# A three-layer graph attention kernel: sloped scores kept in SBUF, a normalisation written as sum and product, and new engine orders

### What is the reference?

```python
def _layernorm(x, axis=-1, eps=1e-05):
    m = jnp.mean(x, axis=axis, keepdims=True)
    v = jnp.var(x, axis=axis, keepdims=True)
    return (x - m) / jnp.sqrt(v + eps)

def gat_layer(x, mask, W, a_src, a_dst, bias, concat):      # layers 1 (H=4, F=128) and 2 (H=1, F=256)
    xl = (x @ W).reshape(B, N, H, F)
    asrc = jnp.einsum('bnhf,hf->bnh', xl, a_src)
    adst = jnp.einsum('bnhf,hf->bnh', xl, a_dst)
    e = jax.nn.leaky_relu(asrc[:, :, None, :] + adst[:, None, :, :], 0.2)
    e = jnp.where(mask[..., None], e, NEG_INF)
    attn = jax.nn.softmax(e, axis=1)
    out = jnp.einsum('bsdh,bshf->bdhf', attn, xl)
    ...

def _L1_gnn_ref(h, adj, W, a):                              # layer 3
    Wh = jnp.einsum('bnf,fo->bno', h, W)
    e = (Wh @ a1)[:, :, None] + (Wh @ a2)[:, None, :]
    e = jnp.where(e > 0, e, 0.2 * e)
    e = jnp.where(adj > 0, e, NEG_INF)
    attention = jax.nn.softmax(e, axis=2)
    kth = jax.lax.top_k(attention, 16)[0][:, :, -1:]
    attention = jnp.where(attention < kth, 0.0, attention)
    return jax.nn.elu(jnp.einsum('bij,bjo->bio', attention, Wh))

h = jnp.maximum(_layernorm(x), 0.0)
x = x + _L0_gnn_ref(adj, h, ...)                            # layer 1, elu, layer 2
h = jnp.maximum(_layernorm(x), 0.0)
x = x + _L1_gnn_ref(h, adj, ...)
```

### Which lines change?

Three things change. First, ScalarE's slope step of stages b and c reads the scores in PSUM and writes them to the score tiles in SBUF; VectorE then masks those tiles in place. A PSUM bank of scores is now free once ScalarE has read it, where before VectorE's last mask step freed it, and the slope step takes over the wait for the score tile's last reader. Second, VectorE writes minus the mean (less_a, less_d) beside the variance, and GpSimd's normalisation is (x + less) * scale in place of (x - mean) * scale; both have two per-row operands. Third, the ORDER lists of TensorE, VectorE, ScalarE and GpSimd and the bank numbers are drawn up anew; the number of warm-up matmuls stays (13 and 5). The weight step wa3 moves from graph 3's attention to the front of the list.

```diff
--- before.py
+++ after.py
@@ -33,70 +33,70 @@
     "pe": """
-        warmA@0 xnT_a0.0@0 xnT_a1.0@1 b1@2 wa1@3 xlHA0.0@4 xlHB0.0@5 xlLB0.0 xlHB1.0@6 xlLB1.0 xnT_a0.1@7
-        xnT_a1.1@0 xlLA0.0 termsT_a.0@1 xlHA1.0@3 xlLA1.0 t_b.0@2,5,1,4 warmB@6 xlHA0.1@6 xlLA0.1 xlHA1.1@7
-        xlLA1.1 wa2@0 pT_bA0.0@3 xlHB0.1@2 xlLB0.1 xlHB1.1@5 pT_bA1.0@1 xlLB1.1 o_bA0.0@4 xnT_a0.2@3 pT_bB0.0@6
...
-        xnT_d1.2@3 o_c0.3@0 o_c1.3@2 whH0.2@5 whL0.2 r_d.2@6 whH1.2@7 whL1.2 pT_d0.1@1 o_d0.1@4 xnT_d0.3@3
-        xnT_d1.3@0 whH0.3@2 whL0.3 whH1.3@6 r_d.3@1 whL1.3 pT_d1.1@5 pT_d0.2@3 o_d1.1@0 pT_d1.2@4 o_d0.2@7
-        o_d1.2@1 pT_d0.3@5 pT_d1.3@3 o_d0.3@0 o_d1.3@4
+        warmA@0 b1@0 xnT_a0.0@1 xnT_a1.0@2 wa1@3 xnT_a0.1@4 xnT_a1.1@5 xlHB0.0@6 xlHB1.0@7 xlLB0.0 xlLB1.0
+        xlHA0.0@1 xlLA0.0 termsT_a.0@2 xlHB0.1@3 xlLB0.1 xnT_a0.2@0 t_b.0@4,6,1,7 xnT_a1.2@2 xlHA1.0@5 xlLA1.0
+        xlHA0.1@0 wa2@3 xlHB1.1@4 xlLB1.1 xlHA1.1@6 xlLA0.1 wa3@1 xnT_a0.3@7 xlLA1.1 pT_bA0.0@4 xlHB0.2@5
+        xlHB1.2@0 termsT_a.1@3 pT_bB0.0@6 xnT_a1.3@2 pT_bB1.0@7 xlLB0.2 xlLB1.2 pT_bA1.0@4 o_bA0.0@6 o_bB0.0
...
+        pT_c0.2@5 pT_c1.2@4 t_c.3@2 o_c0.2@6 o_c1.2@1 pT_d0.0@7 pT_d1.0@5 pT_c0.3@4 pT_c1.3@2 xnT_d0.1@3
+        o_d0.0@0 o_d1.0@6 xnT_d1.1@7 whH0.1@1 whL0.1 o_c0.3@5 o_c1.3@4 r_d.1@2 xnT_d0.2@3 whH1.1@0 xnT_d1.2@7
+        whL1.1 whH0.2@6 whL0.2 r_d.2@5 xnT_d0.3@4 whH1.2@3 whL1.2 xnT_d1.3@2 whH0.3@7 whH1.3@1 whL0.3 r_d.3@0
+        whL1.3 pT_d0.1@6 pT_d1.1@4 o_d0.1@5 o_d1.1@2 pT_d0.2@6 pT_d1.2@4 o_d0.2@0 o_d1.2@3 pT_d0.3@5 pT_d1.3@6
+        o_d0.3@4 o_d1.3@2
...
     "pool": """
-        rstd_a.0 xn_a0.0 xn_a1.0 rstd_a.1 xn_a0.1 xn_a1.1 rstd_a.2 xn_a0.2 xn_a1.2 rstd_a.3 xn_a0.3 norm_bA0.0
-        norm_bA1.0 norm_bB0.0 norm_bB1.0 w2_lo h1_lo0.0 h1_lo1.0 xn_a1.3 norm_bA0.1 norm_bA1.1 norm_bB0.1
-        norm_bB1.1 xb_c.0 w3_lo h1_lo0.1 h1_lo1.1 norm_bA0.2 norm_bB0.2 norm_bA1.2 norm_bB1.2 h1_lo0.2 xb_c.1
-        norm_bA0.3 norm_bA1.3 norm_bB0.3 norm_bB1.3 rstd_d.0 xn_d0.0 xn_d1.0 h1_lo1.2 xb_c.2 xb_c.3 h1_lo0.3
-        h1_lo1.3 rstd_d.1 xn_d0.1 xn_d1.1 rstd_d.2 xn_d0.2 xn_d1.2 add_d0.0 add_d1.0 rstd_d.3 xn_d0.3 xn_d1.3
-        add_d0.1 add_d1.1 add_d0.2 add_d1.2
+        rstd_a.0 xn_a0.0 xn_a1.0 rstd_a.1 xn_a0.1 xn_a1.1 rstd_a.2 rstd_a.3 xn_a0.2 xn_a1.2 xn_a0.3 xn_a1.3
+        norm_bA0.0 norm_bA1.0 norm_bB0.0 norm_bB1.0 w2_lo w3_lo h1_lo0.0 h1_lo1.0 norm_bA0.1 norm_bA1.1
+        norm_bB0.1 norm_bB1.1 norm_bB0.2 norm_bB1.2 norm_bA0.2 norm_bA1.2 xb_c.0 xb_c.1 h1_lo0.1 h1_lo1.1
+        norm_bA0.3 norm_bB0.3 norm_bB1.3 norm_bA1.3 rstd_d.0 xn_d0.0 xn_d1.0 h1_lo0.2 h1_lo1.2 xb_c.2 xb_c.3
+        h1_lo0.3 h1_lo1.3 rstd_d.1 xn_d0.1 xn_d1.1 rstd_d.2 add_d0.0 add_d1.0 xn_d0.2 xn_d1.2 rstd_d.3 xn_d0.3
+        xn_d1.3 add_d0.1 add_d1.1 add_d0.2 add_d1.2
     """,
...
@@ -195,6 +195,7 @@
 
         bn_a, mv_a = ring("bn_a", 2, [P, NC, 6]), ring("mv_a", 2, [P, NC, 2])
         veps_a, rstd_a = ring("veps_a", 2, [P, NC]), ring("rstd_a", 2, [P, NC])
+        less_a = ring("less_a", 2, [P, NC])
         xn_a = ring("xn_a", 2, [P, NC, D])
         hT_hi_a, hT_lo_a = ring("hT_hi_a", 2, [P, NC, KC, P], F32R), ring("hT_lo_a", 2, [P, NC, KC, P], F32R)
         maskT = ring("maskT", NB, [P, NC, N], BF16)
@@ -224,6 +225,7 @@
 
         bn_d, mv_d = ring("bn_d", 2, [P, NC, 6]), ring("mv_d", 2, [P, NC, 2])
         veps_d, rstd_d = ring("veps_d", 2, [P, NC]), ring("rstd_d", 2, [P, NC])
+        less_d = ring("less_d", 2, [P, NC])
         xn_d = ring("xn_d", 2, [P, NC, D])
         hT_hi_d, hT_lo_d = ring("hT_hi_d", 2, [P, NC, KC, P], F32R), ring("hT_lo_d", 2, [P, NC, KC, P], F32R)
         mask_d = ring("mask_d", NB, [P, NC, N], BF16)
@@ -294,9 +296,9 @@
 
         READ = {
             "wa1": (wa1_lo_done, "once"), "b1": (b1_done, "once"), "wa2": (wa2_lo_done, "once"), "w2_sums": (w2_sums_done, "once"), "wa3": (source_lo_done, "once"),
-            "xnT_a": (hT_lo_a_done, "half"), "xlHA": (xlA_done, "half"), "xlHB": (xlB_done, "half"), "termsT_a": (terms_a_done, "whole"), "t_b": (e_b_done[1], "two each"),
+            "xnT_a": (hT_lo_a_done, "half"), "xlHA": (xlA_done, "half"), "xlHB": (xlB_done, "half"), "termsT_a": (terms_a_done, "whole"), "t_b": (l_b_done, "two each"),
             "pT_bA": (pT_b_done[0], "half"), "pT_bB": (pT_b_done[1], "half"), "o_bA": (h1_done, "half"),
-            "xl_cH": (xl_c_done, "half"), "termsT_c": (terms_c_done, "whole"), "t_c": (e_c_done, "both"), "pT_c": (pT_c_done, "half"), "o_c": (y_done, "half"),
+            "xl_cH": (xl_c_done, "half"), "termsT_c": (terms_c_done, "whole"), "t_c": (l_c_done, "whole"), "pT_c": (pT_c_done, "half"), "o_c": (y_done, "half"),
             "xnT_d": (hT_lo_d_done, "half"), "whH": (wh_done, "half"), "r_d": (l_d_done, "both"),
             "pT_d": (pT_d_done, "half"), "o_d": (r_d_done, "half"),
         }
@@ -407,12 +409,12 @@
             def rstd_d_step(b):
                 inverse_spread(b, veps_d, rstd_d, veps_d_done, xn_d_done, rstd_d_done)
 
-            def normalise(b, n, dst, src, mv, scale, scale_done, turned, done):
+            def normalise(b, n, dst, src, less, scale, scale_done, turned, done):
 
                 pool.wait_ge(scale_done, whole(b))
                 wait(pool, turned, half(b, n, 2))
-                nc.gpsimd.tensor_scalar(dst[b % 2][:, n, :], src[:, n, :], mv[b % 2][:, n, 0:1],
-                                        scale[b % 2][:, n:n + 1], ALU.subtract, ALU.mult).then_inc(done, 1)
+                nc.gpsimd.tensor_scalar(dst[b % 2][:, n, :], src[:, n, :], less[b % 2][:, n:n + 1],
+                                        scale[b % 2][:, n:n + 1], ALU.add, ALU.mult).then_inc(done, 1)
 
             def low(dst, full, hi, done):
                 nc.gpsimd.tensor_tensor(dst, full, hi.bitcast(F32), ALU.subtract).then_inc(done, 1)
@@ -420,7 +422,7 @@
             def xn_a_step(b, n):
                 if n == 0:
                     pool.wait_ge(in_x[b], 16)
-                normalise(b, n, xn_a, x_in[b], mv_a, rstd_a, rstd_a_done, xnT_a_mm, xn_a_done)
+                normalise(b, n, xn_a, x_in[b], less_a, rstd_a, rstd_a_done, xnT_a_mm, xn_a_done)
 
             def norm_b(b, n, i):
 
@@ -445,7 +447,7 @@
                 last.then_inc(xb_c_done, 1)
 
             def xn_d_step(b, n):
-                normalise(b, n, xn_d, y[b % 3], mv_d, rstd_d, rstd_d_done, xnT_d_mm, xn_d_done)
+                normalise(b, n, xn_d, y[b % 3], less_d, rstd_d, rstd_d_done, xnT_d_mm, xn_d_done)
 
             def add_d_step(b, n):
 
@@ -533,21 +535,24 @@
                 s = s_b[b % 2]
                 exps(s[:, n], s[:, n], min_b[b % 2][:, n], sum_b[b % 2][:, n], PAIRS[i], p_b_done[i])
 
-            def slope(t):
-
-                return nc.scalar.activation(t, t, ACT.Prelu, bias=0.0, scale=SLOPE, alpha=1 / SLOPE)
+            def slope(dst, src):
+
+                return nc.scalar.activation(dst, src, ACT.Prelu, bias=0.0, scale=SLOPE, alpha=1 / SLOPE)
 
             def l_b_step(b, n):
 
                 act.wait_ge(t_b_mm, half(b, n))
-                for two in banks_of("t_b", None, b)[2 * n:2 * n + 2]:
-                    last = slope(two)
+                for i in range(2):
+                    wait(act, pT_b_mm[i], half(b, n, 2))
+                for j, two in enumerate(banks_of("t_b", None, b)[2 * n:2 * n + 2]):
+                    last = slope(s_b[b % 2][:, n].rearrange("p (i j) s -> p j i s", j=2)[:, j], two.rearrange("p (i s) -> p i s", i=2))
                 last.then_inc(l_b_done, 1)
 
             def l_c_step(b):
 
                 act.wait_ge(t_c_mm, whole(b))
-                slope(banks_of("t_c", None, b)[0]).then_inc(l_c_done, 1)
+                wait(act, pT_c_mm, half(b, 1, 2))
+                slope(s_c[b % 2][:].rearrange("p n s -> p (n s)"), banks_of("t_c", None, b)[0]).then_inc(l_c_done, 1)
 
             def l_d_step(b, n):
 
@@ -709,9 +714,9 @@
                 dve.wait_ge(hi_done, half(b, n))
                 nc.vector.tensor_tensor(place[1], cols, place[0].bitcast(F32), ALU.subtract).then_inc(done, 1)
 
-            def masked(s, sloped, mask, least):
-
-                return nc.vector.tensor_tensor_reduce(s, sloped, mask, 1.0, HIGHEST, ALU.add, ALU.min, least)
+            def masked(s, mask, least):
+
+                return nc.vector.tensor_tensor_reduce(s, s, mask, 1.0, HIGHEST, ALU.add, ALU.min, least)
 
             def low_of(b, n, name, dst, hi, hi_done, done):
 
@@ -729,17 +734,19 @@
                 wait(dve, wh_mm, half(b, n, 2))
                 low_of(b, n, "xnT_d", hT_lo_d, hT_hi_d, hT_hi_d_done, hT_lo_d_done)
 
-            def spread(b, mv, veps, mv_done, read, done):
+            def spread(b, mv, veps, less, mv_done, read, less_read, done):
 
                 dve.wait_ge(mv_done, whole(b))
                 wait(dve, read, whole(b, 2))
+                wait(dve, less_read, half(b, 1, 2))
+                nc.vector.tensor_scalar(less[b % 2][:], mv[b % 2][:, :, 0], -1.0, None, ALU.mult)
```

(61 more changed lines are left out.)

14 lines of the change are left out of this document (added).

### What did one profiled run look like?

How to read it: one execution, slowest core, us unless ns; L and a number is a source line. 1 busy time by engine, 2 the same in 40 slices (tenths; PEclk the granted TensorE clock), 3 DMA queues, 4 the chain that set the end, 5 groups by cost and what they waited for, 6 DMA issues and landing times.

```text
span 119.0 us, 2567 instructions; the slowest of 8 cores (115.4 to 119.0 us)
## 1 busy us (share of the span) xinstructions
PE 102.8 (86%) x724; PEld 90.3 (76%) x724; DVE 85.7 (72%) x347; ACT 81.6 (69%) x231; POOL 67.3 (57%) x91
## 2 busy tenths in 40 slices
...
## 3 DMA queue, kind: packets, MB, share of 16 engines
...
## 4 chain that ended last, share of the span: by engine, by line
PE 40%; DVE 12%; POOL 11%; issue 8%; ACT 6%; POOLq 0%; DVEq 0%; ACTq 0%
PE bank L986 10%; PE bank L962 7%; PE bank L1075 7%; POOL xn_d L414 6%; PE bank L992 5%; PE bank L1009 4%; ACT s_b L526 3%; DVE maskT L758 2%; PE bank L1056 2%; POOL rstd_d L402 2%; PE bank L1127 2%; DVE p_d L879 2%; PE bank L979 1%; DVE s_d L714 1%; ACT s_d L557 1%
## 5 line engine op out<-in xcount | busy, mean ns | idle before, releaser
L430 POOL TENSOR_SCALAR s_b<-s_b,inv_b 128x256 f32<-128x256 f32 x32 | 15.3, 496 | 5.3 <-DVE inv_b L795 5.3
L1075 PE MATMUL bank<-pT_b,xl 128*128 128x128 f32 x128 | 16.5, 281 | 0.0
L526 ACT ACTIVATE s_b<-s_b,min_b 128x256 f32<-128x256 f32 x32 | 15.9, 508 | 0.0
L1075 PEld LDWEIGHTS bank<-pT_b,xl 128*128 128x128 f32 x128 | 15.7, 198 | 0.1
L418 POOL TENSOR_TENSOR h1T_lo<-h1T,h1T_hi 128x512 fp32r<-128x512 f32 x8 | 10.2, 1287 | 8.9 <-DVE h1T L806 8.9
L714 DVE CUSTOM_DVE_ANT_0 s_b<-bank,maskT 128x256 f32<-128x256 f32 x32 | 11.9, 420 | 1.1 <-ACT bank L538 1.0
L501 ACT ACTIVATE pT_b<-bank 128x512 f32<-128x512 f32 x16 | 9.2, 601 | 3.1 <-PE bank L962 3.1
L538 ACT ACTIVATE bank<-bank 128x512 f32<-128x512 f32 x20 | 10.6, 590 | 0.6 <-PE bank L1056 0.5
L414 POOL TENSOR_SCALAR xn_d<-y,mv_d,rstd_d 128x256 f32<-128x256 f32 x8 | 10.4, 1305 | 0.4
L962 PE MATMUL bank<-ident,s_b 128*128 128x128 f32 x64 | 9.7, 283 | 0.9 <-POOL s_b L430 0.9
L986 PE MATMUL bank<-w_hi,hT_hi_a 128*128 128x256 f32 (+1 forms) x32 | 10.3, 338 | 0.0
...
## 6 DMA issues: line engine op xcount, KB each, us to landing
...
```

Source lines behind the costliest of these rows:

```text
L430: last = nc.gpsimd.tensor_scalar(s[:, n, h, :], s[:, n, h, :], inv_b[b % 2][:, n, h:h + 1], 1.0, ALU.mult, ALU.mult)
L526: last = nc.scalar.activation(dst[:, i, :], src[:, i, :], ACT.Exp, bias=bias[:, i:i + 1], scale=-1.0, accum_out=sums[:, i:i + 1])
L1075: last = nc.tensor.matmul(to, xl[b % 2][:, k, h * F:(h + 1) * F], pT_b[b % 2][:, n, h, k, :], start=(k == 0), stop=(k == KC - 1))
```

### How fast was the old version?

| what | value |
|---|---|
| time, median of 3 runs | 120.85 us (119.47 to 121.28) |
| the profiled execution: its time, span of its slowest core | 120.75 us, 119.0 us |
| spans of the eight cores | 115.4 to 119.0 us |
| PE (TensorE matmul) busy | 102.8 us, 86% |
| DVE (VectorE) busy | 85.7 us, 72% |
| ACT (ScalarE) busy | 81.6 us, 69% |
| POOL (GpSimd) busy | 67.3 us, 57% |
| mean granted TensorE clock, by core | 0.942 to 0.971 |

### What happened to the run time?

Change in run time: -1.5%.

The changed kernel takes 119.12 us (median of 20 runs) against 120.70 for the kernel before (20 runs); the ratio is 0.985, with a 95% interval from 0.982 to 0.989. It is faster, by 1.6 us where 3.85 were forecast.

A forecast was written before the change was run, and what follows sets the result against it. The prediction took TensorE's own work to bound the middle, leaving gains only at the two ends: 120.85 minus 2.0 (end), 0.5 (start) and 1.3 (new orders) gives 117.0 us, range 113.5 to 120.5.

The forecast's parts named there:

- the slope's move nearly neutral: ScalarE and VectorE, score stages: same ScalarE work, masks of 420 ns reading SBUF instead of PSUM, banks free a microsecond earlier.
- TensorE sets the middle and the change doesn't touch it: TensorE, 42 to 60 us: busy without a gap at full clock; the change removes none of its work.
- Normalisation comes near 0.5 us as sum and product: GpSimd's normalisation, 1305 ns in the mean: subtraction is slow, not the second per-row operand; sum and product near 0.5 us.
- fall by about 12 us: GpSimd's normalisation: about 16 times 0.75 us freed, nearly all of it off the path.
- 2.0 us at the end and 0.5 at the start: Both ends: shorter normalisation pairs win 2.0 us at the end; earlier first transposes win 0.5 us at the start.
- The new orders win 1.3 us: Engine lists, both ends of the kernel: new orders win back part of the gaps there, counted at 1.3 us.
- the gaps that the forecast had in mind: The gaps at the kernel's start and end, part of which the new orders were to win back, 1.3 us.
- The sum: Whole kernel: 120.85 - 2.0 - 0.5 - 1.3 = 117.0 us.
- The way to the other side: Normalisation stays 1.3 us; new orders open 1 to 3 us middle waits or lengthen TensorE's low-clock start; about 122.5 us.

### Why was the prediction wrong?

**The main cause.** The forecast was 117.0 us against 120.85, and the kernel took 119.12 against 120.70. The step that failed is the one that called the slope's move nearly neutral, because a mask of 420 ns would take as long from SBUF as from PSUM. Put into the kernel before by itself, the move makes it 6.2 us slower (ratio 1.054, 1.046 to 1.061). A mask adds the adjacency mask, in SBUF, to the scores. With the scores in PSUM it took 0.42 us whatever GpSimd did: 96 times over the eight cores it started beside GpSimd's two-input operation on h1, and the longest took 0.43. With both inputs in SBUF it waits until that operation ends: 24 such starts in the changed kernel had a median of 1.03 and a longest of 1.51 us. With the slope's new place and its new waits kept, and the masks reading PSUM again, the kernel took 0.999 of before (0.996 to 1.002). With the slope's move complete, ScalarE's steps fell 5.2 us behind those of the kernel before, 3.4 of them over three groups of held-up masks (1.2, 1.0 and 1.2). So the collision is the cost; the only other thing that differs, that the score banks come free earlier, was not tried by itself.

The Trainium skill, page "SBUF — State Buffer", section "Who interferes with whom", says that a VectorE instruction with two SBUF inputs contends with a GpSimd instruction that reads SBUF, since its second input comes through the read interface that the two share. By that rule, the traces agree: 0.42 us with one input in PSUM, up to 1.51 us with both in SBUF.

**The warning in the trace of before.** On its slowest core (durations: shortest, median, longest in ns) the operation that makes the adjacency mask, with two SBUF inputs, once took 2.70 us beside GpSimd's low part of the second weights, where the other three took at most 0.76:

```profile
L758 DVE SCALAR_TENSOR_TENSOR maskT<-adjT,off_diag x4: 682/726/2700, 20.0 to 61.7; 128x512 bf16<-128x512 int32 x4
```

**Point by point.**

- *TensorE sets the middle and the change doesn't touch it.* Half right. TensorE's own work stayed (102.8 and 103.0 us busy), but from 36 to 60 us, full before, it idled for 1.4 us on the slowest core of the changed kernel, 1.2 of them for a low part that VectorE made behind two held-up operations (4.28 us for the two, 0.68 each undisturbed). These two aren't score masks: the operation that makes the adjacency mask has two SBUF inputs in either kernel, and the new lists put it beside GpSimd's low parts of the weights on all eight cores, where in the profiled execution of the kernel before it was one core.
- *Normalisation comes near 0.5 us as sum and product.* Right: a median of 0.56 us where the difference took 1.22, both with two per-row operands, so it was the difference that was slow. GpSimd's busy time was to fall by about 12 us. It fell by 10.6, from 67.3 to 56.7, where the scores stayed in PSUM, and by 6.2, to 61.1, in the whole change, since the collisions hold up GpSimd as well.
- *That is worth 2.0 us at the end and 0.5 at the start.* Right in sum. The sum and product alone in the kernel before gave 117.31 us, ratio 0.976 (0.965 to 0.987), or 2.8 us; in the new orders, with the difference put back, they are worth about 2 us (1.002 against 0.985). The start was put too low: in the profiled execution of that kernel, its fastest, ScalarE's last step came 4.9 us earlier than in the kernel before, and 1.7 of them were already won at 32 us.
- *The new orders win 1.3 us.* Much too low as a term, for a reason that wasn't foreseen. With both rewrites and the old orders the kernel takes 1.026 of before; with the new ones 0.985. That is 4.8 us, give or take 1.3 (the two medians lie 3.5 us apart), and the traces point to the collisions' damage as what it wins back, more than to the gaps that the forecast had in mind. The new orders don't avoid the collisions: over the masks of the scores and of the adjacency VectorE loses 7.2 us a core, 5.6 with the old orders. But they move them. The masks of stage b lose 2.2 us a core where they lost 4.8, the adjacency mask 3.2 where it lost 0.5, and TensorE's waits for GpSimd's scaling of the scores, 3.5 us with the old orders, are gone. Which moves in the lists do it was not tried.
- *The sum.* In the kernel's own terms it reads 120.7, minus 2.8 for sum and product, plus 6.0 for the slope's move (1.051 between the kernels with both rewrites and with sum and product alone, old orders), minus 4.8 for the orders: 119.1. It closes by construction, as each term is the step from one measured kernel to the next. Two terms that the forecast had at 0 and 1.3 came to 6.0 and 4.8 and nearly cancel, and what was left is less than half of the gain that was forecast. That the kernel came out faster at all is luck as far as the forecast goes: with the 1.3 us that it counted for the orders, this sum would stand at 122.6, slower than before.
- *The way to the other side*, by which the time would have come to about 122.5 us, named new waits in the full middle, which came, but laid them to the orders' packing and to a normalisation that stays slow, not to the masks.

**What the collisions still cost in the changed kernel.** With GpSimd's colliding operations turned into one-input ones it took 116.46 us, ratio 0.959 (0.948 to 0.970), 2.2% below the changed kernel by the medians and 2.6% by the ratios. This is no clean price: GpSimd had 10 us less to do as well, and the masks still lost 2.4 of their 7.2 us a core.

**What stays open.** The new orders were drawn up for banks that come free at the slope. Whether they would do still better with the masks reading PSUM was not tried. Nor are the 6.2 us of the slope's move split between VectorE's lost time (about 4.7 us a core) and the time that GpSimd lost in turn (3.4 us more busy).
